# Butterfly factors of a feed-forward layer: seven low stages applied one by one as 128x128 matrices on TensorE, in place of two composites built on VectorE and GpSimd

### What is the reference?

```python
def butterfly(y, weights, dim):          # dim 1024, 10 stages; stage s mixes i with i ^ 2**s
    for stage in range(weights.shape[0]):
        s = 2 ** stage
        nb = dim // (2 * s)
        yr = y.reshape(*lead, nb, 2, s)
        a, b = yr[..., 0, :], yr[..., 1, :]
        w = weights[stage].reshape(nb, s, 2, 2)
        na = w[..., 0, 0] * a + w[..., 0, 1] * b
        nb2 = w[..., 1, 0] * a + w[..., 1, 1] * b
        y = jnp.stack([na, nb2], axis=-2).reshape(*lead, dim)
    return y
h = x @ W_exp + b_exp                    # 256 -> 1024
h = butterfly(h, up_weights, 1024)
h = gelu(h + up_bias)
h = butterfly(h, down_weights, 1024)
y = h @ W_con + b_con + down_bias        # 1024 -> 256
```

### What does the change do?

The host lays out each low stage as eight 128x128 matrices per direction (float32, 512 KB a stage, mostly zeros). TensorE multiplies the rows of `W_exp` by the matrix of stage 0, ScalarE copies the product from PSUM back over the rows, then stage 1 follows, up to stage 6; then the same for `W_con`, whose high stages now run first. GpSimd has no work there any more, VectorE only the high stages, the low halves of the splits and the rest. ScalarE takes over the high halves of the context weights' split. Loads are reordered, several buffers move, and `x` of the first batch is no longer loaded after the ternary weights, since `L1_W2` is staged elsewhere.

```diff
 @block.sync
-            sp.dma_start(low_w, A["low_w"]).then_inc(once["low_w"], 16)
+            def load_low(e, i):
+                sp.dma_start(mats[i], A[("low_up", "low_down")[e]][i]).then_inc(once[f"mat{i}"], 16)
+            sp.dma_start(high_w, A["high_w"]).then_inc(once["rows_c"], 16)
+            sp.dma_start(rows_c, A["W_con"]).then_inc(once["rows_c"], 16)
+            load_low(0, 0)
+            sp.dma_start(rows_e, A["W_exp"]).then_inc(once["rows_e"], 16)
+            for i in range(1, 5):
+                load_low(0, i)
+            sp.dma_start(stage_ctx, A["wctx"]).then_inc(once["weights_ctx"], 16)
+            for i in range(5, LOW):
+                load_low(0, i)
+            sp.dma_start(fW1, A["L1_W1"]).then_inc(once["weights_ternary"], 16)
+            sp.dma_start(fW2, A["L1_W2"]).then_inc(once["weights_ternary"], 16)
+            sp.wait_ge(once["mixed_up"], NM)
+            load_low(1, 0)
+            sp.dma_start(stage_flat, A["wflat"]).then_inc(once["weights_flat"], 16)
+            sp.wait_ge(once["mixed_up"], 2 * NM)
+            load_low(1, 1)
...
+            sp.dma_start(stage_pad, A["wpad"]).then_inc(once["weights_pad"], 16)
+            for i in range(2, LOW):
+                sp.wait_ge(once["mixed_up"], (i + 1) * NM)
+                load_low(1, i)
...
             load_tokens(A["x"][0:1], once["first"])
             load_context(A["ctxT"][0:1], once["first"])
+            sp.wait_ge(once["st_ctx"], 16)
+            sp.wait_ge(once["staged"], 1)
+            sp.dma_start(KVW[:, 0:2].rearrange("p w s k d -> p w (s k d)"), d_ctxw[:, 0:2]).then_inc(once["kvw"], 16)
             sp.wait_ge(once["first"], 32)
+            sp.wait_ge(once["ternary"], 1)
 @block.tensor
-            pe.wait_ge(once["low_w"], 32)
+            pe.wait_ge(once["rows_e"], 16)
             for i in range(LOW):
-                for n, (row, ring, col) in enumerate(((i, "ring_up", 0), (LOW + i, "ring_down", 2 * HID))):
-                    if i:
-                        pe.wait_ge(once[ring], i)
-                    for c in range(4):
-                        mm = pe.matmul(flat[:, col + c * CH:col + (c + 1) * CH], identf[0:MROW + 2, row:row + 1].to_broadcast([MROW + 2, P]),
-                                       low_w[:, c * CH:(c + 1) * CH], start=True, stop=True)
-                    mm.then_inc(once[("spread_up", "spread_down")[n]], 1)
...
+                pe.wait_ge(once[f"mat{i}"], 16)
+                for m in range(NM):
+                    n = i * NM + m
+                    if n >= UP_RING:
+                        pe.wait_ge(once["put_up"], n - UP_RING + 1)
+                    pe.matmul(PS[:, n % UP_RING, 0:D + 1], mats[i][:, m], rows_e[:, m], start=True, stop=True).then_inc(once["mixed_up"], 1)
+
+            pe.wait_ge(once["high"], 16 * HIGH)
+            for i in range(LOW):
+                pe.wait_ge(once[f"mat{i}"], 32)
+                for g in range(NM // 2):
+                    n = i * (NM // 2) + g
+                    if n >= DOWN_RING:
+                        pe.wait_ge(once["put_down"], n - DOWN_RING + 1)
+                    o = PS[:, UP_RING + n % DOWN_RING, :]
+                    pe.matmul(o[:, 0:D], mats[i][:, 2 * g], rows_c[:, 2 * g], start=True, stop=True)
+                    pe.matmul(o[:, D:2 * D], mats[i][:, 2 * g + 1], rows_c[:, 2 * g + 1], start=True, stop=True).then_inc(once["mixed_down"], 1)
...
+            pe.wait_ge(once["put_up"], LOW * NM)
             pe.wait_ge(once["wsum"], 2)
             pe.wait_ge(once["pool"], 1)
-            pe.matmul(SLOT["S0"][:, 0:2], onesf[:], wsc[:, 0:2], start=True, stop=True).then_inc(once["pe"], 1)
+            pe.matmul(PS[:, UP_RING - 1, 0:2], onesf[:], wsc[:, 0:2], start=True, stop=True).then_inc(once["pe"], 1)
 @block.scalar
+            def ctx_hi(w):
+                if w >= 4:
+                    act.wait_ge(once["ctx_lo"], w - 3)
+                act.activation(ctx_split[:, w, 0], stage_ctx[:, w], ACT.Copy, scale=WS).then_inc(once["ctx_hi"], 1)
             for i in range(LOW):
+                for m in range(NM):
+                    n = i * NM + m
+                    act.wait_ge(once["mixed_up"], n + 1)
+                    act.activation(rows_e[:, m], PS[:, n % UP_RING, 0:D + 1], ACT.Copy).then_inc(once["put_up"], 1)
+                if i in (3, 4):
+                    act.wait_ge(once["weights_ctx"], 16)
+                    for w in range(4):
+                        ctx_hi(4 * (i - 3) + w)
+            act.wait_ge(once["weights_flat"], 16)
+            for i in range(LOW):
+                for g in range(NM // 2):
+                    n = i * (NM // 2) + g
+                    act.wait_ge(once["mixed_down"], n + 1)
+                    act.activation(rows_c[:, 2 * g:2 * g + 2], PS[:, UP_RING + n % DOWN_RING, :].rearrange("p (m d) -> p m d", d=D), ACT.Copy).then_inc(once["put_down"], 1)
+                if i < 5:
+                    act.activation(Wf[:, 2 * i:2 * i + 2, 0]...)       # high half of two weights, 128x1024
+                if i == 5:
+                    act.wait_ge(once["weights_pad"], 16)
+                    act.activation(Wp[:, :, 0]...)
 @block.gpsimd
-            for i in range(LOW):
-                pool.wait_ge(once["ring_down"], i + 1)
-                butterfly(pool, once["down"], low_down, low_down_t, ring_down[:, i % 2], LOW - 1 - i, i, True)
 @block.vector
-            low_stage(0)
-            low_stage(1)
+            dve.wait_ge(once["rows_c"], 32)
+            for i, stage in enumerate((2, 1, 0)):
+                high_stage(rows_c, 1, stage, True, i == 0)
+            for w in range(len(CTXW)):
+                dve.wait_ge(once["ctx_hi"], w + 1)
+                dve.scalar_tensor_tensor(ctx_split[:, w, 1], stage_ctx[:, w], WS, ctx_split[:, w, 0], ALU.mult, ALU.subtract).then_inc(once["ctx_lo"], 1)
...
+            dve.wait_ge(once["put_up"], LOW * NM)
+            for stage in range(HIGH):
+                high_stage(rows_e, 0, stage, False, False)
+            for i in range(5):
+                dve.wait_ge(once["flat_hi"], i + 1)
+                lo = dve.scalar_tensor_tensor(Wf[:, 2 * i:2 * i + 2, 1]...)
+            lo.then_inc(once["staged"], 1)
+            dve.wait_ge(once["pad_hi"], 1)
...
             dve.wait_ge(once["pe"], 1)
-            then(dve.tensor_scalar(wsc[:, 2:4], SLOT["S0"][:, 0:2], 1.0 / (HID * D), EPS, ALU.mult, ALU.max))
+            then(dve.tensor_scalar(wsc[:, 2:4], PS[:, UP_RING - 1, 0:2], 1.0 / (HID * D), EPS, ALU.mult, ALU.max))
```

More of the change, by code:

```diff
@@ L54 @@
 FLAT_N, PAD_N = KD * D, GH * D
-N_LOADS = 19
+N_LOADS = 13
+UP_RING, DOWN_RING = 5, 3
 class Ledger:
@@ L272, in area @@
             return v if dt == F32 else v.bitcast(dt)
[L275 to L279, removed]
+        stage_flat = area(0, len(FLAT) * FLAT_N)
+        stage_ctx = area(28, len(CTXW) * FLAT_N).rearrange("p (w n) -> p w n", n=FLAT_N)
+        ctx_split = area(20, len(CTXW) * 2 * FLAT_N, F16).rearrange("p (w s n) -> p w s n", s=2, n=FLAT_N)
+        stage_pad = area(44, len(PADDED) * PAD_N)
+        high_t = area(52, NM * (D + 1)).rearrange("p (n q d) -> p n q d", n=2, q=NM // 2)
+        lamr = area(60.125, 6 * P)
+        gwf = area(63.125, KD * NE)
         spare = KX[:, :, :, :].rearrange("p l h c -> p (l h c)").bitcast(F32)
-        low_w = spare[:, 0:2 * HID]
         brf = spare[:, 2 * HID:2 * HID + D]
@@ L376, in build @@
         bvh = area(25, 2 * D, F16, rows=1).rearrange("p (s d) -> p s d", s=2)
[L380 to L389, removed]
+        q_mats = QS[:, :, :, :].rearrange("p b h c -> p (b h c)").bitcast(F32).rearrange("p (n m c) -> p n m c", m=NM, c=P)
+        k_rows = KS[:, :, :, :].rearrange("p b h c -> p (b h c)").bitcast(F32)
+        rows_e = k_rows[:, 0:NM * (D + 1)].rearrange("p (m d) -> p m d", d=D + 1)
+        mats = [q_mats[:, n] for n in range(4)] + [k_rows[:, NM * (D + 1):NM * (D + 1) + HID].rearrange("p (m c) -> p m c", c=P)] + \
+               [Wexp[:, k].rearrange("p (m c) -> p m c", c=P) for k in range(KD)]
+        rows_c = RT[:, :, :]
         high_w = sm[:, 0:2 * HIGH * 2 * NM].rearrange("p (e s q rc) -> p e s q rc", e=2, s=HIGH, rc=4)
         fW1 = X[:, :, :].rearrange("p t d -> p (t d)")
-        fW2 = H[:, :, :].rearrange("p t d -> p (t d)")
+        fW2 = XT[:, :, :, :].rearrange("p s k c -> p (s k c)").bitcast(F32)
         PS = ctx.enter_context(nc.psum_tensor("ps", [P, 8, CH], F32))
@@ L423, in build @@
         once = {n: ctx.enter_context(nc.semaphore("u_" + n)) for n in (
-            "load", "lambda", "ternary", "first", "kvw", "pe", "act", "dve", "pool", "ctxw", "staged", "low_w", "rows_e", "spread_up", "spread_down", "ring_up", "ring_down",
-            "up", "down", "high", "wsum", "store0", "store1", "store2", "store3")}
+            "load", "lambda", "lambda_exp", "ternary", "first", "kvw", "ident", "pe", "dve", "pool", "rows_c", "rows_e", "weights_ctx", "weights_flat", "weights_pad",
```

(128 more changed lines are left out.)

### What did one profiled run look like?

The page is one execution under the profiler, slowest core; times in us unless marked ns, Lnnn a source line. Parts: engine busy times, 40 slices in busy tenths (PEclk is TensorE's granted clock), DMA queues, the critical chain, the costliest instruction groups (busy, mean ns, idle before and its releaser), DMA issues.

```text
span 4237.4 us, 55220 instructions
## 1 busy us (share of the span) xinstructions
PE 3515.1 (83%) x21566; PEld 1896.7 (45%) x21566; DVE 2263.7 (53%) x5103; ACT 1522.9 (36%) x2282; POOL 355.5 (8%) x270
## 2 busy tenths in 40 slices
PE   5378788788788669998889897897987989888889
PEld 2233333333343358887445343453344543444534
DVE  8866467467467346665653435634436244363343
ACT  2134334334434324443442223423224332254322
POOL 6000001001001124443000000000000000000000
PEclk8689989989989889999999998998998999999989
DMA  3230230230320377775111302113021032201130
GB/s 122 84 106 9 96 78 10 99 75 9 106 68 9 63 199 243 224 227 161 34 26 26 63 1 61 26 23 52 16 51 35 1 37 52 49 13 26 26 63 11
DMA packets 207063, 284.62 MB, mean 67 GB/s; under 512 B 100906, under 2 KB 165052, under 8 KB 190206
## 3 DMA queue, kind: packets, MB, share of 16 engines
q1 hardware_dynamic: 189765, 260.41, 23.3%
q0 software_dynamic: 17024, 20.53, 2.5%
HBM read 202.20 MB, written 77.23 MB: 66 GB/s over the span
## 4 chain that ended last, share of the span: by engine, by line
PE 53%; DVE 26%; ACT 8%; DMA 7%; issue 4%; SPq 2%; POOL 1%; DVEq 0%; ACTq 0%; another core or an unknown queue 0%; POOLq 0%
PE ps L874 5%; PE ps L821 5%; DVE max_parts L2055 5%; PE ps L1381 5%; PE ps L823 5%; PE ps L822 5%; PE ps L1012 3%; PE ps L1227 3%; PE ps L1234 3%; PE ps L972 2%; DVE minus_max_context L2191 2%; ACT arena L1551 2%; PE ps L995 2%; PE ps L1155 2%; DMA q_stack<-in_exp_W 2%
## 5 line engine op out<-in xcount | busy, mean ns | idle before, releaser
L874 PE MATMUL ps<-ternary_W,ident 128*128 128x512 f16 x2420 | 736.3, 415 | 130.1 <-ACT arena L1612 42.2
L2055 DVE TENSOR_REDUCE max_parts<-ps 128x1 f32<-128x512 f32 (+3 forms) x768 | 383.5, 551 | 160.5 <-PE ps L975 119.2
L1483 ACT ACTIVATE arena<-ps 128x256 f32<-128x256 f32 (+7 forms) x512 | 318.7, 650 | 408.6 <-PE ps L995 235.6
L874 PEld LDWEIGHTS ps<-ternary_W,ident 128*128 128x128 f16 x2420 | 238.8, 104 | 473.1 <-issue 143.8
L1551 ACT ACTIVATE arena<-ps 77x1024 f32<-77x1024 f32 x192 | 190.4, 1016 | 269.9 <-PE ps L1147 265.0
L1975 DVE CAST arena<-arena 128x256 f16<-128x256 f32 (+3 forms) x424 | 160.9, 379 | 230.3 <-ACT arena L1649 148.4
L2468 DVE TENSOR_REDUCE max_parts<-ps 128x1 f32<-128x512 f32 x256 | 169.9, 688 | 173.1 <-PE ps L1354 170.7
L1977 DVE TENSOR_TENSOR arena<-arena 128x256 f16<-128x256 f32 (+3 forms) x424 | 245.8, 580 | 14.6
L1713 ACT ACTIVATE arena<-ps 128x1024 f32<-128x1024 f32 x128 | 130.5, 1023 | 331.6 <-PE ps L1370 331.6
L1381 PE MATMUL ps<-arena 128*96 128x512 f32 x512 | 246.1, 592 | 1.7 <-ACT arena L1713 1.7
L1649 ACT ACTIVATE arena<-ps,arena 128x256 f32<-128x256 f32 x312 | 147.7, 473 | 259.6 <-PE ps L823 249.5
(11 more groups left out here) (445 smaller groups left out, 7375.2 us busy)
## 6 DMA issues: line engine op xcount, KB each, us to landing
arena<-scr_expert_weights SPq DMA_DIRECT2D x52, 1024.0 KB, 7.6
k_stack<-scr_expert_weights SPq DMA_DIRECT2D x26, 1024.0 KB
q_stack<-in_exp_W SPq DMA_DIRECT2D x16, 1024.0 KB, 10.9
scr_expert_weights<-k_stack SPq DMA_DIRECT2D x16, 1024.0 KB, 4.9
q_stack<-scr_q SPq DMA_DIRECT2D x108, 128.0 KB, 3.9
scr_q<-arena SPq DMA_DIRECT2D x48, 256.0 KB, 2.8
k_stack<-scr_q SPq DMA_DIRECT2D x72, 128.0 KB, 4.1
scr_q<-arena SPq DMA_DIRECT2D x16, 512.0 KB, 4.3
```

The costliest lines, as they stand in the source:

```text
L874: pe.matmul(s[:, 0:CH], ident[:], Wq1[:, 0, 0:CH], start=True, stop=True)
L1483: act.activation(PR[:, n % NP, kt * P:T], slot(L, "ST", g, kt, j)[:, kt * P:T], ACT.Exp).then_inc(*did("act", L, "exp", g, kt, j))
L2055: dve.tensor_reduce(mpart[:, j * NT + t, c:c + 1], slot(L, "S", g, t, j, c)[:, 0:n], AX, ALU.max).then_inc(*frees("dve", L, "S", g, t, j, c))
```

### How fast was the old version?

| | before |
|---|---|
| median of 3 | 4243.52 us (4238.97 to 4251.61) |
| profiled execution, its time | 4239.16 us |
| its span | 4237.4 us |
| PE busy | 3515.1 us (83%) |
| DVE busy | 2263.7 us (53%) |
| ACT busy | 1522.9 us (36%) |
| POOL busy | 355.5 us (8%) |
| mean granted TensorE clock | 0.922 |

### What was predicted before the run?

VectorE bounds the preparation before, TensorE and ScalarE in turn afterwards: up loop to 46 us, down to 76, tail of 13 to 89, 3 for loads, near 92 us. 4243.5 - 97 = 4146 us, range 4130 to 4168.

### Did it help?

The kernel now needs 2.5% less time.

| | before | after |
|---|---|---|
| median | 4245.86 us (8 runs) | 4138.87 us (4128.73 to 4144.38, 8 runs) |
| ratio | 1 | 0.9749, 95% interval 0.9732 to 0.9767 |
| profiled execution, its time | 4239.16 us | 4134.47 us |
| its span | 4237.4 us | 4132.0 us |
| end of VectorE's last copy of the preparation | 189.6 us | 80.6 us |

The account below looks back on a forecast made before the run.

Parts of the forecast that it names:

- VectorE's chain bounds the stretch: Preparation, up to VectorE's copy of the turned W_exp at 189.6 us: VectorE's waits through its low stages set its length.
- the long multiplies are long beside GpSimd: VectorE's low stages in the preparation: beside GpSimd one multiply of 128x512 takes up to 4.46 us.
- a low stage costs about 4 us on TensorE or ScalarE: New low stages: eight matmuls in 5.56 or 3.69 us, or ScalarE's copies; seven stages take 28 us.
- the loops end at 76 us: Up and down low stages on TensorE and ScalarE: up ends at 46 us, down adds 28 + 2 us.
- The eight context copies: Copies ScalarE puts between the up low stages, counted as 5 us of the 46 us.
- what ends last behind the loops: End of the preparation: only after the down loop comes the ternary sums' matmul, and VectorE's operations behind it.
- VectorE's tail behind the ternary sums: End of the preparation: six operations of 1.3 us, the last copy of 2.3 us and small ones, 13 us.
- 6.5 MB more of loads cost 3 us: Loads of the preparation grow to 17.5 MB, 45 us at 407 GB/s, mostly hidden; 3 us allowed.
- the forecast 92 us: End of the changed kernel's preparation: 89 us with VectorE's tail, plus 3 us allowed for loads.
- The way to slower: Matrices load at about 100 GB/s, so the preparation ends at 196 us, 4250 us in all; slower given chance 0.01.
- what follows is unchanged: The kernel behind the preparation keeps its time, so the total falls by the preparation's 97 us.

### Why was the prediction right, and which of its steps was not?

The main cause of the measured outcome: VectorE's own list of work set the end of the preparation, and the change takes out of it both its low-stage operations and the time for which GpSimd's low-stage operations held it up. The preparation ended at 189.6 us and ends at 80.6 us; VectorE was busy for 157.8 us of it before and is busy for 64.3 us now. With GpSimd's and VectorE's low stages left out of the kernel before, it ended at 115.0 us, so 74.6 of the 109 us are these two chains. GpSimd's alone, left out, gave 44.9 us, and VectorE's alone 32.9 us, together 77.8 us, nearly the sum. The other 34.4 us are accounted for from the traces and not shown by a run: in the kernel without low stages VectorE waited 45.3 us, 22.9 us of it for loads that its low stages had covered, and in the changed kernel, with its new order, 14.7 us; 3.4 us of a split went to ScalarE. The kernel before itself waited 29.4 us, so measured against that the waits shrank by 14.7 us.

- **That VectorE's chain bounds the stretch, and that the new kernel ends it about 97 us sooner, 4146 us in all.** Right: 109.0 us in the preparation, 107 us in the medians, 4138.87 us in all. That the total lies 7 us from the forecast is in part luck, since errors of opposite sign stand behind it, as the steps below show.

- **That the long multiplies are long beside GpSimd.** The prediction named this only in passing, with the 4.46 us of one multiply, and put no price on it; it is the largest single share. With GpSimd's stages left out, VectorE's 42 low-stage operations took 39.9 us in place of 66.1 us, the context splits 8.9 us in place of 25.2 us, and the scalar multiplies of the down high stages 8.4 us in place of 16.6 us; 44.9 us of this reached the end. The trace of the kernel before shows it by itself, without any run (timeline, the start of the first down high stage and its end):

```profile
109.00 0.35 DVE L1822 TENSOR_SCALAR arena<-x_channels_hi_lo,small_work 128x256 f32<-128x256 f32 x1
109.27 1.90 DVE L1824 TENSOR_SCALAR arena<-x_channels_hi_lo,small_work 128x256 f32<-128x256 f32 x1
109.28 1.73 POOL L468 TENSOR_TENSOR butterflied_W_exp<-butterflied_W_exp,k_stack 128x512 f32<-128x512 f32 x1 [6.06 <-ACT k_stack L1405]
...
117.82 1.37 DVE L1822 TENSOR_SCALAR arena<-x_channels_hi_lo,small_work 128x256 f32<-128x256 f32 x1
119.11 0.34 DVE L1824 TENSOR_SCALAR arena<-x_channels_hi_lo,small_work 128x256 f32<-128x256 f32 x1
```

  The same operation takes 0.35 us just before GpSimd starts, 1.9 us in step with it, and 0.34 us as soon as it has stopped (its last instruction runs from 117.71 us for 1.34 us). With VectorE's up stages alone left out of the kernel before, a GpSimd addition of 1.27 us took 6.39 us under one VectorE instruction of 6.87 us: each engine holds the other up for whole instructions. They need not alternate one for one. GpSimd's instructions around VectorE's multiply that starts at 91.14 us and takes 4.46 us:

```profile
89.52 3.33 POOL L468 TENSOR_TENSOR butterflied_W_exp<-butterflied_W_exp,k_stack 128x512 f32<-128x512 f32 x1 [8.13 <-ACT k_stack L1405]
92.81 1.85 POOL L469 TENSOR_TENSOR butterflied_W_exp<-butterflied_W_exp,k_stack 128x512 f32<-128x512 f32 x1
```

  VectorE's multiply ends at 95.60 us, 0.94 us behind the second of them, and alone it takes 1.08 us: two of GpSimd's instructions went ahead of it. The Trainium skill, "SBUF — State Buffer", section "Who interferes with whom", describes a port pair that the two share as an exclusive lock held for a full instruction; VectorE needs it when it reads two SBUF tensors beside a GpSimd instruction that reads SBUF, or in a two-port mode. The trace agrees for the multiplies of two SBUF tensors (1.08 us alone, up to 4.46 us beside GpSimd). For the scalar multiplies (0.35 us and 1.9 us) no row names the mode, but their prices fit a two-port one: 0.35 us for 256 columns and 1.28 us for 2048 are 0.52 ns for each further column, while operations on two tensors (0.42 us for 256, 0.69 us for 512) pay about twice that, 1.05 ns.

- **That a low stage costs about 4 us on TensorE or ScalarE, and the loops end at 76 us.** The mechanism was right and its size was off; they ended at 63.4 us. A stage takes 3.5 us, not 4 (the down loop took 24.8 us for seven), since eight matmuls of 256 columns follow every 0.43 us at a granted clock of 1.00, its level of 2.4 GHz, all the way from 10 to 60 us. The prediction weighed in a set of eight matmuls of the kernel before that took 5.56 us. It came after TensorE had idled for 20 us: the granted clock had been 0.50, the level of 1.2 GHz, since 110 us, and rose to 1.00 only between 162 and 163 us, well into the set; the set that took 3.69 us ran at 1.00 throughout. ScalarE's copies are not 4 us a stage either: by the prediction's own prices eight of 257 columns are 3.3 us and four of 512 are 2.5 us, and they took 3.1 and 2.4 us. The eight context copies that ScalarE puts between up stages cost TensorE two waits of 0.65 us, not 5 us: ScalarE needs 3.1 us for the copies of a stage of 3.5 us and catches up.

- **That what ends last behind the loops is TensorE's matmul of the ternary sums, so that VectorE's ternary weights start when the loops end.** This step failed. The matmul had its result at about 63.7 us, and VectorE came to it at 69.93 us, from its own work: three up high stages from 41.9 to 58.9 us, the low halves of the flat weights 5.8 us and of the padded ones 2.3 us, and 3 us of small operations. The prediction compared only the high stages with the loop beside them (under 21 us, and they took 16.9 us) and left the rest of VectorE's list out of the sum. With three of the seven down stages left out of the changed kernel, in a single run, the loop ended 10.5 us sooner and the preparation 0.9 us, with a load wait 1.4 us shorter. The two errors, a loop put 12.6 us too long and 6.2 us of VectorE's queue forgotten, cancelled by half.

- **That VectorE's tail behind the ternary sums takes 13 us.** It took 10.65 us (69.93 to 80.58 us): six operations 7.7 us, the copy 2.3 us, and small ones.

- **That 6.5 MB more of loads cost 3 us.** What shows of the later loads on VectorE is one wait of 2.2 us, inside the list above. Of the 11.4 us by which the preparation ended sooner than the forecast 92 us, 6.1 us lie in the start of the tail, 2.3 us in the tail and 3 us in this allowance. The way to slower, loads at 100 GB/s, did not come about: they ran at 424 to 431 GB/s from 10 to 30 us and at 289 to 414 GB/s from there to 60 us, and behind the first load TensorE never waited for a matrix. Two sums of the prediction are slightly off, without effect on the forecast: 17.5 MB at 407 GB/s are 43 us and not 45, and the slower way adds up to 192 us (175, 4 and 13) and not 196.

- **That what follows is unchanged.** Behind the preparation the spans were 4047.8 us before and 4051.4 us after, and between 4046.5 and 4060.0 us in the four runs that left parts out, with no order that follows the preparation's length. Single executions of the kernel before differ by 24 us, so a few us there can't be told.

### What carries over to other kernels?

An engine that ends 70 us early is not off the critical path if another engine's instructions are held up by its own: see whether the same instruction takes the same time while the other engine works and while it rests, before its work is called free. When a bound is taken away, write down the whole remaining queue of every engine up to the common end, in program order, and take the latest; a comparison of one block with the loop beside it is not that. A dense multiply by a mostly empty 128x128 matrix on an engine that idles (3.5 us a stage for both rows and copies) can be much cheaper than the sparse product on a loaded one, if its 512 KB a stage come in under other work.

### What did the runs show of the hardware?

- VectorE and GpSimd hold each other up in both directions, and by whole instructions: the first two 128x512 multiplies of each low stage, 1.08 us alone, took 2.0 us on average over the seven stages and up to 4.46 us, scalar multiplies of 0.35 us became 1.9 us, and a GpSimd addition of 1.27 us became 6.39 us. ScalarE's 128x2048 copies out of PSUM took 1.88 us with GpSimd and without it.
- One core loaded 128-partition tensors, mostly in packets of 4 to 16 KB, at 424 and 431 GB/s over 10 us each, with three engines busy.
- The granted TensorE clock stayed at 1.00 through 50 us of small float32 matmuls with no pause over 0.65 us, and the first stage, from 10.1 to 16.1 us, took 6.0 us in place of 3.5 at the same granted 1.00: its first matmuls followed every 0.86 us, twice the later spacing, after TensorE had done nothing since the start. So the granted clock of the profile does not show this slower start.
